# The experts' output biases added by VectorE from repeated rows in place of a TensorE product

### What is the reference?

```python
def ffn(x, Wg, bg, W1, b1, W2, b2):            # layer 0 (exact gelu), layer 2 (relu)
    combine = softmax weights of the top 2 of x @ Wg + bg, zero elsewhere   # [tokens, 8]
    h = act(einsum('btd,edh->bteh', x, W1) + b1)                            # 8 experts, 512 wide
    y = einsum('bteh,ehd->bted', h, W2) + b2
    return einsum('bted,bte->btd', y, combine)
# layer 0: x = x + layer_norm(xn + ffn(xn)) * gamma + beta, with xn = layernorm(x)
# layer 2: x = x + ffn(layernorm(x))
# layer 1: gated units of 16 experts and a shared one; layer 3: as layer 2 without b1 and b2
```

### Which lines change?

combT, its turn and copy, the b2 product and the zeroed b2 tiles go. b2 of layer 0 and of layer 2 is loaded by one DMA each as a row of 8 x 128 numbers repeated over 128 partitions (512 KB each). VectorE adds expert n's bias as `acc = b2_rows[n] * comb[:, n] + acc`, eight steps a turn, placed in the accumulation after the experts that BIASES lists. The addition of beta to x becomes a step of its own, wanted only by post_apply. The scheduler's steps and arrival times follow, and the URGENCY table (some 150 lines, left out here) holds other ranks, so the steps of all engines stand in another order throughout.

```diff
@@ -39,7 +39,7 @@
 E16, STEPS1 = 16, 5
 CH1 = 2 * STEPS1
 WEIGHS = (CH1 + 3) // 4
-B2_AFTER = 2
+BIASES = {1: (0, 1), 2: (2,), 3: (3,), 4: (4,), 5: (5, 6), 6: (7,)}
 WARM, FIRST_WARM, WARM_GAP, SHORT_GAP = 0.223, 0.43, 0.45, 0.3
 LN_EPS = 1e-5
 WINDOW, DEV_POW = 16.0, 128.0
...
@@ -82,8 +82,8 @@
 
     arrive = {}
     for name, at in (("start", 0.9), ("x", 3.5), ("ctx", 4.4), ("wa", 4.4), ("places", 4.6), ("wc", 5.4), ("lens", 4.6), ("heads0", 7.6), ("moe0_0", 9.1), ("keyrows", 9.8), ("moe0_1", 11.2),
-                     ("small", 11.9), ("b2", 12.1), ("moe0_2", 15.2), ("moe0_3", 18.4), ("moe0_4", 21.8), ("wq0", 24.0), ("heads1", 25.9), ("heads2", 28.3), ("gated", 36.3), ("wq1", 36.5),
-                     ("wq2", 39.2), ("moeB", 51.0)):
+                     ("small", 11.9), ("moe0_2", 15.2), ("moe0_3", 18.4), ("moe0_4", 21.8), ("b2_0", 23.5), ("wq0", 24.8), ("heads1", 25.9), ("heads2", 28.3), ("gated", 36.3), ("wq1", 36.5),
+                     ("wq2", 39.2), ("b2_2", 41.0), ("moeB", 52.5)):
         arrive[name] = add("dma " + name, "arrive", name, cost=at)
 
 
...
@@ -189,16 +189,13 @@
         we = add("pool", "weights", *a, cost=1.75, after=[ga, oh], rank=2)
         chain["oh"] = we
         chain["m"] = we
-        if i in (0, 2):
-            ct = add("tensor", "comb", *a, cost=0.11, after=[we], rank=1)
-            chain["m"] = add("scalar", "comb", *a, cost=0.18, after=[ct], rank=1)
         return fc, we
 
     def experts(i, g):
         a = (i, g)
         fc, we = front(i, g)
-        if i < 3:
-            b2 = add("tensor", "b2", *a, cost=0.24, after=[chain["m"], arrive["b2"]], rank=2)
+        if i == 0:
+            beta = add("vector", "beta", g, cost=0.3, after=[arrive["small"], ("vector", "experts_apply", 0, g)], rank=9)
         gelu, out, acc, first_acc = {}, {}, {}, {}
         for e in range(E8):
             loaded = {0: arrive["moe0_%d" % max(n for n, at in enumerate(MOE0_FROM) if at <= e)], 2: arrive["moeB"], 3: None}[i]
...
@@ -212,15 +209,15 @@
             for k in range(HC):
                 out[e] = add("tensor", "out", *a, e, k, cost=0.223, rank=4, after=[gelu[e], first_acc.get(e - 1), chain["y"] if e == 0 else None])
             first_acc[e] = acc[e] = add("vector", "out", *a, e, cost=0.36, after=[out[e], we, acc.get(e - 1)], rank=2)
-            if i < 3 and e == B2_AFTER:
-                chain["m"] = acc[e] = add("vector", "b2", *a, cost=0.34, after=[b2, acc[e]], rank=2)
+            for n in BIASES.get(e, ()) if i < 3 else ():
+                acc[e] = add("vector", "bias", *a, n, cost=0.35, after=[we, arrive[f"b2_{i}"], acc[e]], rank=5)
         chain["gelu"], chain["out"], chain["y"] = gelu[E8 - 1], out[E8 - 1], acc[E8 - 1]
         x_done[g] = acc[E8 - 1]
         if i == 0:
             st = add("vector", "post_stats", g, cost=0.53, after=[x_done[g]], rank=0)
             ro = add("pool", "post_root", g, cost=0.6, after=[st])
             sc = add("vector", "post_scale", g, cost=0.4, after=[st], rank=0)
-            x_done[g] = add("vector", "post_apply", g, cost=0.385, after=[ro, sc], rank=0)
+            x_done[g] = add("vector", "post_apply", g, cost=0.385, after=[ro, sc, beta], rank=0)
 
     def gated(i, g):
         fc, we = front(i, g)
...
@@ -512,8 +513,7 @@
         tau_rows = sb("tau_rows", [P, G])
         q_bias = [sb(f"q_bias{w}", [P, G, NB]) for w in range(HEAD_LAYERS)]
         small = sb("small", [P, SMALL_N])
-        b2_0 = sb("b2_0", [P, P])
-        b2_2 = sb("b2_2", [P, P])
+        b2_rows = {i: sb(f"b2_rows{i}", [P, E8 * P]) for i in (0, 2)}
         gated_w = sb("gated_w", [P, GATED_N])
         moeA = sb("moeA", [P, MOE_N])
         moeB = sb("moeB", [P, MOE_N])
...
@@ -576,7 +576,6 @@
         w2 = sb("w2", [P, 1])
         comb = [sb(f"comb{g}", [P, P]) for g in range(G)]
         spread = [sb(f"spread{g}", [P, CH1 * P]) for g in range(G)]
-        combT = [sb(f"combT{g}", [P, P]) for g in range(G)]
         hT = [sb(f"hT{n}", [P, HC * P]) for n in range(2)]
 
         psS = ctx.enter_context(nc.psum_tensor("psS", [P, 4, 512], F32))
...
@@ -697,17 +696,16 @@
             load(sp, keyrows, "keyrows", 0, GK, "keyrows_in")
             experts_in(1)
             sp.dma_start(small[:, :], t["small"]).then_inc(s["small_in"], 16)
-            sp.wait_ge(s["b2_zeroed"], 2)
-            sp.dma_start(b2_0[0:E8, :], t["b2_0"]).then_inc(s["b2_in"], 16)
-            sp.dma_start(b2_2[0:E8, :], t["b2_2"]).then_inc(s["b2_in"], 16)
             for n in range(2, len(MOE0_FROM) - 1):
                 experts_in(n)
+            sp.dma_start(b2_rows[0][:, :], t["b2_0"].rearrange("e d -> (e d)").partition_broadcast(P)).then_inc(s["b2_in0"], 16)
             load(sp, heads[0], "heads0", HEADS["wq"].start, HEADS["wq"].stop, "wq_in0")
             for w in range(1, HEAD_LAYERS):
                 load(sp, heads[w], f"heads{w}", HEADS["wk"].start, HEADS_N, f"heads_in{w}")
             sp.dma_start(gated_w[:, :], t["gated"]).then_inc(s["gated_in"], 16)
             for w in range(1, HEAD_LAYERS):
                 load(sp, heads[w], f"heads{w}", HEADS["wq"].start, HEADS["wq"].stop, f"wq_in{w}")
+            sp.dma_start(b2_rows[2][:, :], t["b2_2"].rearrange("e d -> (e d)").partition_broadcast(P)).then_inc(s["b2_in2"], 16)
             sp.dma_start(moeB[:, :], t["moe2"]).then_inc(s["moeB_in"], 16)
             sp.wait_ge(s["y_ps"], MOE0_TURNS)
             sp.dma_start(moeA[:, :], t["moe3"]).then_inc(s["moe3_in"], 16)
...
@@ -720,8 +718,6 @@
         @block.gpsimd
         def _(pool):
             pool.memset(half[:, :], -0.5).then_inc(s["half_ready"], 1)
-            pool.memset(b2_0[:, :], 0.0).then_inc(s["b2_zeroed"], 1)
-            pool.memset(b2_2[:, :], 0.0).then_inc(s["b2_zeroed"], 1)
             for g in range(G):
                 pool.memset(comb[g][:, :], 0.0).then_inc(s["comb_zeroed"], 1)
             pool.wait_ge(s["half_ready"], 1)
...
@@ -934,10 +930,6 @@
                     last = act.activation(ths[:, :], lg[:, E16:E16 + 1], ACT.Tanh, scale=0.5)
                 last.then_inc(s["gate_ready"], 1)
 
-            def comb_turned(i, g):
-                act.wait_ge(s["combT_ps"], turn_t(i, g) + 1)
-                copy_out(combT[g][0:E8, :], ps_route[0:E8, :], "combT_ready")
-
             def spread_comb(g, c):
 
                 act.wait_ge(s["comb_ready"], turn_f(1, g) + 1)
...
@@ -995,9 +987,7 @@
             dve.memset(still[:, :], 0.0).then_inc(s["zeroed"], 1)
             dve.memset(m_pad[:, :], 0.0).then_inc(s["zeroed"], 1)
             dve.memset(ones[:, :, :], 0.0).then_inc(s["zeroed"], 1)
-            for g in range(G):
-                dve.memset(combT[g][:, :], 0.0).then_inc(s["zeroed"], 1)
-            dve.wait_ge(s["zeroed"], 3 + G)
+            dve.wait_ge(s["zeroed"], 3)
             for j in range(NJ):
                 dve.memset(ones[:, j, j * HD:(j + 1) * HD], 1.0).then_inc(s["ones_ready"], 1)
 
...
@@ -1157,14 +1147,15 @@
             def acc_of(i, g):
                 return acc0[g][:, :] if i == 0 else x_of(g)
 
-            def b2(i, g):
-
-                n = G * (i // 2) + g
-                dve.wait_ge(s["b2_ps"], n + 1)
-                dve.tensor_tensor(acc_of(i, g), acc_of(i, g), ps_b2, ALU.add).then_inc(s["b2_added"], 1)
-                if i == 0:
-                    link(dve.tensor_tensor(x_of(g), x_of(g), small_w("beta"), ALU.add))
-                dve.wait_ge(s["b2_added"], n + 1)
+            def beta(g):
+                dve.wait_ge(s["small_in"], 16)
+                dve.tensor_tensor(x_of(g), x_of(g), small_w("beta"), ALU.add).then_inc(s["beta_added"], 1)
+
+            def add_bias(i, g, e):
+                if e == 0:
+                    dve.wait_ge(s["comb_ready"], turn_f(i, g) + 1)
+                    dve.wait_ge(s[f"b2_in{i}"], 16)
+                link(dve.scalar_tensor_tensor(acc_of(i, g), b2_rows[i][:, e * P:(e + 1) * P], comb[g][:, e:e + 1], acc_of(i, g), ALU.mult, ALU.add))
 
             def add_expert(i, g, e):
                 n = turn_e(i, g, e)
...
@@ -1183,6 +1174,7 @@
 
             def post_apply(g):
                 dve.wait_ge(s["post_rstd"], g + 1)
+                dve.wait_ge(s["beta_added"], g + 1)
                 dve.scalar_tensor_tensor(x_of(g), post[:, :], rstd["post"][:, g:g + 1], x_of(g), ALU.mult, ALU.add).then_inc(s["f0_done"], 1)
                 dve.wait_ge(s["f0_done"], g + 1)
 
...
@@ -1378,10 +1370,6 @@
                 pe.wait_ge(s["xn_ready"], f + 1)
                 if f == 0:
                     pe.wait_ge(s["alignT_ready"], 1)
-                elif f <= G or i == 3 and g == 0:
-                    pe.wait_ge(s["b2_added"], f if f <= G else 2 * G)
-                elif i == 2 and g:
-                    pe.wait_ge(s["b2_added"], G + 1)
                 else:
                     pe.wait_ge(s["comb_ready"], f)
                 pe.transpose(ps_xnT, xa[g][:, :], ident).then_inc(s["xnT_ps"], 1)
...
@@ -1391,16 +1379,6 @@
                 pe.wait_ge(s["small_in"], 16)
```

(85 more changed lines are left out.)

223 lines of the change are left out of this document (84 added, 139 removed).

### What does the profiler show before the change?

How to read it: one execution, slowest core, us unless ns; L and a number is a source line. 1 busy time by engine, 2 the same in 40 slices (tenths; PEclk the granted TensorE clock), 3 DMA queues, 4 the chain that set the end, 5 groups by cost and what they waited for, 6 DMA issues and landing times.

```text
span 172.2 us, 4856 instructions; the slowest of 8 cores (170.5 to 172.2 us)
## 1 busy us (share of the span) xinstructions
PE 161.0 (94%) x1850; PEld 150.1 (87%) x1850; DVE 86.4 (50%) x275; ACT 92.4 (54%) x245; POOL 41.7 (24%) x125
## 2 busy tenths in 40 slices
PE   7499999999998889989999999999999799999992
PEld 7398999899987768878899999999999799899992
DVE  3657343347237996677864725437254462542111
ACT  2537786555898454025656564674467427534240
POOL 8302763630004630213075001140012300022000
PEclk9979999999999999999999999999999999999999
DMA  5899999999400996000000000000000000000000
GB/s 118 235 282 338 338 317 360 359 329 343 179 4 0 365 337 280 0 4 0 4 0 4 0 4 0 0 6 0 4 2 4 0 0 4 4 0 15 0 4 15
DMA packets 3654, 18.33 MB, mean 106 GB/s; under 512 B 672, under 2 KB 1840, under 8 KB 2864
## 3 DMA queue, kind: packets, MB, share of 16 engines
q1 hardware_dynamic: 3200, 17.64, 31.3%
q10 hardware_dynamic: 432, 0.38, 1.0%
HBM read 17.89 MB, written 0.13 MB: 105 GB/s over the span
## 4 chain that ended last, share of the span: by engine, by line
PE 76%; ACT 6%; DVE 5%; issue 4%; DMA 4%; POOL 3%; ACTq 1%; DVEq 0%; POOLq 0%
PE psH L1231 27%; PE psY L1231 27%; PE psS L1231 17%; DMA first<-in_first 4%; ACT hT L965 2%; PE psH L1464 2%; PE psM L1231 1%; ACT probs L914 1%; DVE xq L1020 1%; PE psS L1312 1%; ACT L965 1%; DVE m_pad L1111 1%; POOL rstd_heads L756 1%; POOL rstd_experts L756 1%; ACT L914 1%
## 5 line engine op out<-in xcount | busy, mean ns | idle before, releaser
L965 ACT ACTIVATE hT<-psH,small 128x128 f32<-128x128 f32 x128 | 36.5, 372 | 18.3 <-PE psH L1231 15.5
L1231 PE MATMUL psY<-moeA,hT 128*128 128x128 f32 x256 | 35.4, 281 | 1.2 <-DVE x L1173 0.6
L1231 PE MATMUL psH<-xnT,moeA 128*128 128x128 f32 x256 | 34.6, 277 | 0.0
L1231 PEld LDWEIGHTS psY<-moeA,hT 128*128 128x128 f32 x256 | 31.1, 191 | 3.2 <-ACT hT L965 0.9
L1231 PEld LDWEIGHTS psH<-xnT,moeA 128*128 128x128 f32 x256 | 31.4, 192 | 0.6 <-ACT xnT L853 0.2
L1173 DVE SCALAR_TENSOR_TENSOR x<-psY,comb,x 128x128 f32<-128x128 f32 x32 | 11.2, 349 | 27.9 <-PE psY L1231 24.0
L756 POOL TENSOR_TENSOR rstd_experts<-mv_experts,half 128x1 f32<-128x1 f32 x8 | 4.4, 552 | 70.0 <-DVE mv_experts L1014 70.0
L961 ACT ACTIVATE hT<-psH 128x512 f32<-128x512 f32 x16 | 9.6, 597 | 16.5 <-PE psH L1231 15.1
L1231 PE MATMUL psY<-moeB,hT 128*128 128x128 f32 x128 | 18.2, 280 | 0.0
L1231 PE MATMUL psH<-xnT,moeB 128*128 128x128 f32 x128 | 17.8, 276 | 0.0
L1231 PEld LDWEIGHTS psY<-moeB,hT 128*128 128x128 f32 x128 | 15.9, 191 | 0.7 <-issue 0.4
(11 more groups left out here) (176 smaller groups left out, 233.6 us busy)
## 6 DMA issues: line engine op xcount, KB each, us to landing
moeB<-in_moe SPq DMA_DIRECT2D x1, 4096.0 KB, 34.0
moeA<-in_moe SPq DMA_DIRECT2D x1, 4096.0 KB, 16.9
moeA<-in_moe SPq DMA_DIRECT2D x3, 1024.0 KB, 11.9
gated_w<-in_gated SPq DMA_DIRECT2D x1, 1920.0 KB, 21.7
heads<-in_heads SPq DMA_DIRECT2D x3, 516.0 KB, 15.4
moeA<-in_moe SPq DMA_DIRECT2D x2, 512.0 KB, 9.0
heads<-in_heads SPq DMA_DIRECT2D x3, 256.0 KB, 21.8
small<-in_small SPq DMA_DIRECT2D x1, 188.5 KB, 8.8
```

Of the source, the lines that this page charges most:

```text
L965: last = act.activation(dst[:, cols], bank[:, cols], ACT.Relu if i == 2 else ACT.Gelu, bias=b1)
L1231: return pe.matmul(o, l, r, start=start, stop=stop)
```

### How fast was the old version?

| | before |
|---|---|
| median of 3 runs | 174.64 us (174.09 to 175.31) |
| the profiled execution: its own time | 174.06 us |
| its span, slowest core | 172.2 us (8 cores: 170.5 to 172.2) |
| TensorE busy | 161.0 us (94%) |
| VectorE busy | 86.4 us (50%), 275 instructions |
| ScalarE busy | 92.4 us (54%) |
| GpSimd busy | 41.7 us (24%) |
| DMA | 18.33 MB |
| chain that ended last | TensorE 76%, ScalarE 6%, VectorE 5%, issue 4%, DMA 4%, GpSimd 3% |

### What did the forecast say?

The prediction took TensorE, busy 161.0 of 172.2 us, to bound the kernel. It summed 174.6 - 1.3 (passes) - 0.3 (hand-overs) + 0.3 (VectorE) = 173.3, leaned to 173.2 us, range 171.4 to 175.2.

### What happened to the run time?

Slower: a run takes 2.0% more time than it did.

The changed kernel takes 178.2 us (median of 4 runs, 177.61 to 178.76) where the kernel before took 174.38 us beside it: a ratio of 1.0201, 95% interval 1.0163 to 1.0238, slower: by 3.8 us between the medians, by 3.5 us by the ratio. The prediction was 173.2 us with a range up to 175.2.

The account below looks back on a forecast made before the run.

Parts of the forecast that it names:

- The order, step by step: All engines' queues: the rebuilt sequence of steps could move the end by half a microsecond either way.
- TensorE's twelve passes: Eight passes of combT and four turns of comb leave TensorE's full stretches: 1.3 us off the end.
- shorter hand-overs: TensorE, ScalarE, TensorE, VectorE exchanges go and the router's PSUM tile is free sooner: 0.3 us saved.
- VectorE's multiply-adds: 32 more on VectorE, 350 to 528 ns each, 11 to 17 us, mostly hidden beneath TensorE: 0.3 us charged.
- The loads: 1 MB of repeated rows: about 3 us of DMA, before weights needed only tens of microseconds later.
- The strongest other way: Two of four expert turns: eight biases, 2.8 us each turn, half on the chain towards the next attention: 176.1 us.

### Why was the prediction wrong?

**The main cause.** The change made the kernel 2.0% slower, 178.2 us against 174.4, because it also reordered the steps of all engines, and the new order is bad up to the end of the first expert turn (layer 0, entry 0, the first 35 us). With every bias left out the new order still had a ratio of 1.0234 to the kernel before; the old order without the biases had 1.0025. With the old order up to the end of that turn and the new one behind it, the whole change with all its arithmetic had 1.0038. The converse holds too: without the biases, the new order up to that point and the old one behind it had 1.0243.

What is bad in it, from the traces. First, the start: on cores with a full clock TensorE's first expert product comes at 16.9 us instead of 13.0, and the first addition of an expert's result at 21.3 instead of 18.0. Two things make it late. VectorE has the statistics for the norm of the experts' input at 13.5 us instead of 11.0, because it runs both entries' steps side by side ahead of them; and GpSimd then works the norm out behind ten small steps that need keyrows, 0.8 us more on that core and 2.5 us on the slowest, where keyrows landed at 14.0. Second, the turn itself: 3.6 us lie between the results of experts 2 and 3 (up to 4.6 where VectorE waited longest for the repeated rows), where the old order has at most 2.1 from expert 1 on; its one long step, 2.9 to 4.1 us, is that from expert 0 to 1, for which the new order takes 2.8. The turn ends 4.2 us late, and 3.3 us of it are left at the end.

What each of the two is worth can only be estimated. In the new order without the biases the stretch from the first expert product to the last addition of the turn took 18.8 us on seven of eight cores; in the old order without them it took 17.0 us on the three cores that had their weights in time. On a core with a full clock the new order began at 16.1 and ended the turn at 34.95 us, the old one ended it at 31.65. With 17.0 us from 16.1 the end would have been 33.1: some 1.5 us for the start and 1.8 us for the turn, by this estimate. The old order also takes up delays, as cores that began anywhere from 12.8 to 14.3 us ended the turn between 31.1 and 31.9; in the new one the end follows the start. With the biases moved behind experts 5 and 6 and GpSimd's wait taken out of the new order, the kernel stayed at 1.0188: VectorE's late statistics and the longer turn remained, and half of the cores had their first inputs late.

**Why such an order came about** is open. The scheduler is told that the repeated rows arrive at 23.5 us, and two biases stand right behind expert 1, whose result VectorE had at 21.9 us before, so the late rows suggest themselves. The end that the program's own plan works out went from 164.9 to 168.4 us with the change, 3.5 us later, close to what was measured. But the changed program's plan worked out with its bias steps left out still ends at 167.8 us, with the expert products just as late in starting and 3.2 us between the additions of experts 2 and 3. So 2.9 of the 3.5 us come into the plan without any bias, with the new table of ranks; why the table holds these ranks is not on record. The danger of early biases is measured all the same: in the old order with the biases at those places VectorE waited 6.3 us, TensorE stood idle for 5.0 us and then ran for some 6 us at a granted clock of 0.50, and the kernel took 181.6 us; with the eight biases behind experts 5 and 6 it took 176.1.

**The order, step by step.** The prediction charged the new order with half a microsecond either way. It cost 3.7 us (2.1% of 175: the ratio 1.0234 of the new order without the biases over the 1.0025 of the old). This is the step that failed, and it outweighs all others.

**TensorE's twelve passes.** The prediction took 1.3 us for them at 0.11 us a pass, and 0.3 us for shorter hand-overs, off the end, since the stretches around them were full. With them left out of the kernel before, and the biases with them, the time was 175.5 us against 175.2: nothing. This was the second step that failed. TensorE was busy 10.00 of 10 us, but weights in layer 0 and the attention's chain in layer 2 were ready only just in time: after the product was gone, the turn (transpose) of the maxima began at 97.10 us instead of 97.05 and the next attention at 113.27 instead of 113.22, with a wait of 0.2 to 0.3 us ahead of each where there had been less or none. In the Trainium skill, "Perfetto Trace Analysis", section "Identifying the Most-Contended Engine", it is stated that the busy share of matmuls is not a good measure of how close a kernel is to the roofline, since pipelined matmuls look smaller in the trace. No run here measures that distance. What this case adds is another caution: matmuls busy for 161.0 of 172.2 us looked as if TensorE's work set the time, and twelve passes less changed nothing.

**VectorE's multiply-adds.** The size of one was right at the lower end (348 to 352 ns against 350 to 528 taken), and most of it hid. The 528 ns was no time of one instruction but the mean of two, 0.35 us and 0.70 us, the second beside a GpSimd addition of 0.69 us that had started 0.13 us before it. The price charged for the multiply-adds was 0.3 us. Two pairs of kernels differ by them and their loads: the old order with eight biases late against the old order with none gives 0.4% (1.0067 less 1.0025), the order with only its first turn old gives 0.6% (1.0038 with the biases, 0.9977 without). That is 0.7 to 1.1 us, with intervals about as wide as the differences.

**The loads.** The prediction looked at the weights behind the repeated rows, and they did come in time. It did not ask when the rows themselves are wanted. They were issued at 9.7 us and landed at 28.6 on the slowest core, behind the experts' weights in the queue, in a turn that VectorE began to add up at 20 us in the kernel before. In the new order this wait was not what cost the time: with the eight biases moved behind experts 5 and 6 the ratio was 1.0253, no better than the 1.0201 of the change.

**The strongest other way** that the prediction named was biases on the chains towards the next attention in two of four expert turns, 176.1 us. The direction was that of the result, the mechanism was not: with the old order, VectorE's full load and the first eight biases late the ratio was 1.0067.

### What carries over to other kernels?

When a change moves an operand to a later load, set its landing time (from the trace, with the queue in front of it) against the moment at which an in-order engine first reaches the step that wants it: eight steps of 0.35 us made the kernel 5.5 us slower at one place of VectorE's queue than at another. A rebuilt order is a change of its own, to be costed as one; its early part counts most where the bounding engine is full afterwards, since 4.2 us lost by 36 us were 3.3 us at the end. And work taken off the busiest engine can be worth nothing: here twelve passes fewer left the time where it was, since the waits that end at the same moment did not move.

### What did the runs show of the hardware that was not expected?

TensorE's clock fell for a few microseconds early on in some cores of most kernels, and in most traces such a core was the slowest; the changed kernel is an exception, its slowest core had 1.000. In the kernel before it was core 5, the slowest, and with both early waits out of the new order core 7, again the slowest (windows of 2 us, the clock third from the end):

```profile
8.00:10.00 2.00, 1.91 (x9) 1.92 (x10) 1.82 (x8) 0.87 (x3) 0.26 (x1) 0.50 1.02 214
10.00:12.00 2.00, 2.00 (x14) 1.89 (x12) 0.33 (x2) 0.56 (x2) 0.00 (x0) 0.71 0.94 291
```
```profile
10.00:12.00 2.00, 2.00 (x9) 1.87 (x9) 1.90 (x10) 1.67 (x5) 0.00 (x0) 0.50 1.01 290
12.00:14.00 2.00, 2.00 (x14) 1.86 (x12) 0.81 (x5) 0.93 (x3) 0.00 (x0) 0.72 0.99 329
```

Both had waited about 2 us for the first inputs just before (2.00 and 2.24). With both waits out, the four cores with a mean clock of 0.995 or more had spans of 173.3 to 174.1 us and the four at 0.985 to 0.990 had 175.3 to 176.0, so that part of what the earlier start gave on a full-speed core did not reach the time.

VectorE was slower beside GpSimd. In the changed kernel, core 5, beside GpSimd's additions of 16.68 to 19.42 us and behind them:

```profile
17.38 0.79 DVE L1152 TENSOR_TENSOR x<-x,small 128x128 f32<-128x128 f32 x1
...
22.72 0.29 DVE L1152 TENSOR_TENSOR x<-x,small 128x128 f32<-128x128 f32 x1
```

The same addition took 0.79 us and 0.29 us. The Trainium skill, "SBUF — State Buffer", section "SBUF: two separate sides", states that the two engines share a port pair by an exclusive lock for a whole instruction, also where VectorE has two inputs in SBUF and GpSimd reads there; with that rule the trace agrees. The multiply-add of 0.70 us in the kernel before, from which the prediction's upper bound of 528 ns came, fits it too: it ran beside a GpSimd addition, and its like without one took 0.35 us. That the lock is the cause was not put to a test of its own.
